# First layer's experts: where beta is added, and the order of relus and squares

## The diff under test

On ScalarE the two relus for the next group now stand ahead of a tile's squares, and the copies of the transposed weights stand after the squares of the fourth tile (`i == 3`). On TensorE the transposes follow the fourth tile, the products with beta for groups 0 and 1 follow the fifth, those for groups 2 and 3 the eighth. On VectorE the first two beta groups are added to `h` after the second pair of tiles, the other two after the fourth pair. `weighted_rows` takes the groups as an argument; its other caller passes all of them.

```diff
--- before.py
+++ after.py
@@ -677,14 +677,14 @@
             nc.scalar.activation(sm[:, 1, :], sm[:, 0, :], ACT.Exp).then_inc(exp0_act, 1)
             for i in I:
                 g, j = i // GT, i % GT
-                if i == 1:
+                if g + 1 < NG:
+                    hidden0(g + 1, 2 * j)
+                    hidden0(g + 1, 2 * j + 1)
+                squares(i)
+                if i == 3:
                     for c in G:
                         src = tr.full(act, ("combT0", c))
                         nc.scalar.copy(combT[0:E0, c * GC:(c + 1) * GC], src[0:E0, :]).then_inc(tr.emptied, 1)
-                squares(i)
-                if g + 1 < NG:
-                    hidden0(g + 1, 2 * j)
-                    hidden0(g + 1, 2 * j + 1)
                 if i > GT and j == 1:
                     root(V_D, g - 1)
 
@@ -1088,13 +1088,19 @@
 
             for n in range(4):
                 take_z(n)
-            for g in G:
-                s = slice(g * GT, (g + 1) * GT)
-                src = tr.full(dve, ("beta0", g)).rearrange("p (i f) -> p i f", i=GT)
-                nc.vector.tensor_tensor(h[:, s, :], src, h[:, s, :], ALU.add).then_inc(tr.emptied, 1)
-            tr.taken(dve, ("beta0", NG - 1))
+            def add_beta(groups):
+                for g in groups:
+                    s = slice(g * GT, (g + 1) * GT)
+                    src = tr.full(dve, ("beta0", g)).rearrange("p (i f) -> p i f", i=GT)
+                    nc.vector.tensor_tensor(h[:, s, :], src, h[:, s, :], ALU.add).then_inc(tr.emptied, 1)
+                tr.taken(dve, ("beta0", groups[-1]))
+
             for i in range(0, NT, 2):
                 add_tiles(i)
+                if i == 2:
+                    add_beta((0, 1))
+                if i == 6:
+                    add_beta((2, 3))
                 if i % GT:
                     stats(h, i // GT)
                 elif i:
@@ -1439,11 +1445,10 @@
                         ins = nc.tensor.transpose(dst[0:n, j * P:(j + 1) * P], comb[:, g * GT + j, 0:n], ident[:])
                     ins.then_inc(tr.filled, 1)
 
-            def weighted_rows(queue, key, ckey, n, w):
+            def weighted_rows(queue, key, ckey, n, w, groups):
 
                 tr.taken(pe, (ckey, NG - 1))
-                for g in G:
-                    tr.taken(pe, (ckey, g))
+                for g in groups:
                     dst = queue.fill(pe, (key, g))
                     for j in range(GT):
                         i = g * GT + j
@@ -1498,9 +1503,12 @@
                     if g + 1 < NG:
                         hidden0(g + 1, 2 * j)
                         hidden0(g + 1, 2 * j + 1)
-                    if g * GT + j == 1:
+                    if g * GT + j == 3:
                         combine_transposed("combT0", E0, comb0_ready)
-                        weighted_rows(tr, "beta0", "combT0", E0, w_beta)
+                    if g * GT + j == 4:
+                        weighted_rows(tr, "beta0", "combT0", E0, w_beta, (0, 1))
+                    if g * GT + j == 7:
+                        weighted_rows(tr, "beta0", "combT0", E0, w_beta, (2, 3))
 
             def project(g):
                 tr.taken(pe, ("xT_d", g))
@@ -1665,7 +1673,7 @@
             shared1(3, 0)
             shared1(3, 1)
             combine_transposed("combT1", ES, comb1_ready)
-            weighted_rows(tm, "b2", "combT1", ES, w_b2)
+            weighted_rows(tm, "b2", "combT1", ES, w_b2, G)
 
             pe.wait_ge(tr.emptied, len(tr.at))
             pe.wait_ge(expert_ready, 1)
```

## What the kernel has to compute

```python
logits = xf @ Wg
topv, topi = jax.lax.top_k(logits, TOP_K)          # TOP_K = 2
gate_w = jax.nn.softmax(topv, axis=-1)
h = jax.nn.relu(jnp.einsum('td,edh->teh', xf, W1) + b1[None])
y = jnp.einsum('teh,ehd->ted', h, W2) + b2[None]
mu = jnp.mean(y, axis=-1, keepdims=True)
var = jnp.mean((y - mu) ** 2, axis=-1, keepdims=True)
y = (y - mu) / jnp.sqrt(var + EPS) * gamma[None] + beta[None]
y_sel = jnp.take_along_axis(y, topi[:, :, None], axis=1)
out = jnp.sum(gate_w[:, :, None] * y_sel, axis=1)
```

## The kernel as it stood

| | |
|---|---|
| time, median of 3 runs | 556.64 us (556.52 to 561.61) |
| profiled execution, its own time | 561.13 us |
| its span | 559.2 us |
| mean granted clock of TensorE | 0.898 |

### One profiled run, no edit

One profiled execution on the slowest core, in us unless ns is written; L12 is line 12 of the kernel. 1 busy time (PEld: TensorE's weight loads), 2 busy tenths in 40 slices (PEclk: granted clock), 3 DMA queues, 4 the chain that ended last, 5 costly groups with the idle time before them and its releaser, 6 DMA issues.

```text
span 559.2 us, 10170 instructions
## 1 busy us (share of the span) xinstructions
PE 470.7 (84%) x2884; PEld 361.2 (65%) x2884; DVE 330.8 (59%) x1119; ACT 279.9 (50%) x892; POOL 182.0 (33%) x188
## 2 busy tenths in 40 slices
PE   5679996898979877657998999979999999999900
PEld 3434433566648655645656586669999999999800
DVE  1792667668626879997179955024555555555406
ACT  4442976643555668532114773315556556656500
POOL 6620000000000000002100006777777777777740
PEclk9969997799977989965995999988999999999965
DMA  6560000000000000384000202222122222111137
GB/s 205 150 212 0 1 0 1 1 1 0 2 0 1 1 2 0 115 370 192 2 0 2 84 2 49 59 58 60 55 59 56 55 58 54 57 54 55 53 114 294
DMA packets 11713, 35.44 MB, mean 63 GB/s; under 512 B 4721, under 2 KB 5451, under 8 KB 11147
## 3 DMA queue, kind: packets, MB, share of 16 engines
q1 hardware_dynamic: 5451, 20.23, 9.7%
q0 software_dynamic: 6208, 14.55, 9.3%
HBM read 27.36 MB, written 7.41 MB: 62 GB/s over the span
## 4 chain that ended last, share of the span: by engine, by line
PE 61%; DVE 17%; ACT 8%; POOL 5%; issue 4%; DMA 3%; SPq 0%; DVEq 0%; POOLq 0%
PE pst L1292 47%; PE pst L1643 4%; POOL sb_work L460 3%; DVE sb_bn L783 2%; PE pst L1466 2%; ACT sb_sq L655 2%; PE pst L1535 2%; POOL ys L496 2%; DVE sb_x_row L797 2%; DVE sb_early L1060 2%; DMA sb_late<-ys 2%; DVE sb_h L1081 2%; PE pst L1677 1%; ACT sb_work L645 1%; DVE sb_late L1081 1%
## 5 line engine op out<-in xcount | busy, mean ns | idle before, releaser
L760 ACT ACTIVATE sb_sq<-pst,sb_b1T 128x128 f32<-128x128 f32 x316 | 90.1, 368 | 68.9 <-PE pst L1292 68.9
L1292 PE MATMUL pst<-sb_xT,sb_zc 128*128 128x128 f32 x632 | 85.5, 279 | 1.9 <-DVE sb_xT L1263 1.9
L1292 PE MATMUL pst<-sb_work,sb_sq 128*128 x632 | 83.8, 276 | 0.4 <-ACT sb_sq L760 0.4
L487 POOL DMA_INDIRECT sb_area<-rows,sb_row_list x56 | 54.7, 976 | 86.8 <-DVE sb_row_list L1225 70.0
L1292 PEld LDWEIGHTS pst<-sb_xT,sb_zc 128*128 128x128 f32 x632 | 78.2, 195 | 3.1 <-issue 2.3
L1292 PEld LDWEIGHTS pst<-sb_work,sb_sq 128*128 128x128 f32 x632 | 76.9, 192 | 0.7 <-issue 0.6
L475 POOL TENSOR_TENSOR sb_h<-sb_h,sb_row 128x512 f32<-128x512 f32 x4 | 5.0, 1262 | 219.2 <-DVE sb_x_row L797 219.2
L1292 PE MATMUL pst<-sb_xT,sb_w_e 128*128 128x512 f32 x128 | 65.9, 643 | 5.2 <-ACT sb_work L645 4.6
L496 POOL DMA_INDIRECT ys<-sb_area,sb_dest_list x56 | 54.6, 975 | 17.1 <-issue 9.8
L1261 DVE COPY sb_zc<-sb_early 128x512 f32 x79 | 34.9, 442 | 36.5 <-issue 29.6
L655 ACT ACTIVATE sb_sq<-pst 128x128 f32<-128x128 f32 x128 | 33.4, 280 | 24.3 <-DVE sb_early L1060 24.3
(11 more groups left out here) (284 smaller groups left out, 818.0 us busy)
## 6 DMA issues: line engine op xcount, KB each, us to landing
sb_work<-in_ffn_w SPq DMA_DIRECT2D x1, 4096.0 KB, 14.3
sb_early<-in_ffn_w SPq DMA_DIRECT2D x1, 4096.0 KB, 12.4
sb_late<-ys SPq DMA_DIRECT2D x4, 512.0 KB, 6.7
sb_row<-in_rows SPq DMA_DIRECT2D x1, 1216.0 KB, 7.7
rows<-sb_x_row SPq DMA_DIRECT2D x1, 1152.0 KB, 4.2
sb_w_e<-in_moe_w SPq DMA_DIRECT2D x2, 512.0 KB
sb_w_e<-in_ffn_w SPq DMA_DIRECT2D x2, 512.0 KB, 3.9
sb_xT<-ys SPq DMA_DIRECT2D x2, 512.0 KB, 7.9
```

The lines of the kernel that those rows point to most:

```text
L487: pool.indirect_dma_start(out=xin(n), out_offset=None, in_=rows_dram[0:T, :], in_offset=bass.IndirectOffsetOnAxis(ap=row_list[:, n:n + 1], ...
L760: ins = nc.scalar.activation(hT[:, n % 2, f, :], bank[4 + n % 2][:, f * P:(f + 1) * P], ACT.Gelu, bias=b1T[:, bass.ds(e * FC + f, 1)])
L1292: return nc.tensor.matmul(out_, lhsT, rhs, start=start, stop=stop)
```

## A guess before measuring

VectorE was taken to bound the expert stage's start, waiting for beta in `h`; 11 us gained, 5.5 lost, 2.8 of adds and 3 gained made about 6 us, so 550.5 us, range 545.5 to 554.5.

## On the chip

New time over old: 0.9848, so faster.

The change takes the kernel from 556.64 us to a median of 549.76 us in four runs (548.02 to 551.28); four runs of the kernel before had a median of 559.12 us beside it. The ratio is 0.9848, 95% interval 0.9803 to 0.9894. The profiled execution took 549.25 us, its span is 547.4 us.

A forecast was written before the change was run, and what follows sets the result against it.

The forecast's parts named there:

- VectorE starts near 162.3, some 11 us earlier: Head of the expert stage: with beta moved away, the first pair needs only the roots of tiles 0 and 1.
- 5 to 6 us more: Behind the head: TensorE stops in the transposes, beta products precede tile 5's, so VectorE waits 5 to 6 us more.
- perhaps 3 us come back: At the groups' first tiles: relus ahead of squares end TensorE's 5.7 us of waits, giving VectorE perhaps 3 us.
- The sum: Whole stage: 11 us gained, 5.5 lost, 2.8 of adds, 3 gained, about 6 us, with nothing behind hiding it.
- The way to slower: Late combine copies lower TensorE's clock and waiting relus delay squares: 8 us beyond the loss, 559 us; chance of slower 0.04.

## Review

### Why the prediction came out as it did

The main cause of the gain is the order on ScalarE: two relus ahead of a tile's squares. With that part alone the kernel took 550.2 us (ratio 0.9859, 0.9782 to 0.9935), with the whole change 549.76 us (0.9848, 0.9803 to 0.9894), and with beta moved alone 556.94 us, no change (0.9981, 0.9942 to 1.0021). In the traces the expert stage took 92.23 us before, 83.51 with the whole change, 83.11 with the relus alone and 92.19 with beta moved alone. The prediction had the time right (550.5 us against 549.76) and put most of the gain in the wrong place.

- **"VectorE starts near 162.3, some 11 us earlier": right.** Counted from the stage's beginning, the first pair of tiles starts 11.00 us earlier, held by the squares and the root of the second tile, as said. But these 11 us are no gain of the whole stage: with beta moved alone the head is as short (7.91 us), and the second, the fourth and the sixth pair lose what it gained. And with the relus ahead and beta left where it was, the first pair starts 6.58 us earlier too, because the hidden products ahead of the transposes no longer wait for ScalarE.
- **"5 to 6 us more" of waits behind the transposes and beta products: the mechanism was right and the size near.** The second pair became 6.34 us longer: two adds took 1.29 us, and the waits for outputs grew from 1.80 to 6.58 us. Leaving beta out took 9.58 us off the changed stage, more than the 5.5 of waits and 2.8 of adds that the prediction charged for it, since without it VectorE no longer waits for any output behind the head. In the traces nearly half of it was one order: with the first two copies of the weights ahead of the fourth tile's squares the stage was 4.73 us shorter still (547.11 us, a median 2.65 us lower), and then the moved beta was worth 4.33 us of stage over the relus alone.
- **"perhaps 3 us come back" through the relus: the term that was mis-sized.** It counted TensorE's 5.7 us of waits at the groups' first tiles only. The waits of the hidden products for their banks are not in it; the stage of the kernel before has three of them:

```profile
PE pst L1292 <- ACT sb_work L645: 4.6, 3, 2.7
```

With the relus ahead, beta moved or not, the trace has none. The order is worth 8.7 us of the stage when beta has been moved (92.19 to 83.51, 6.30 of it in the fourth pair) and 9.1 when it has not (92.23 to 83.11, 6.58 of it in the head). The hidden products have two banks; a relu behind the squares ties TensorE to VectorE's takings, as the squares need them, and one ahead of them lets TensorE run a tile ahead.
- **The sum: errors that cancel.** By the prediction beta's place was worth 11 less 5.5 less 2.8, so 2.7 us, and the relus 3. Measured, beta's place is worth 0.04 us by itself and costs 0.40 with the relus ahead (one trace each; the times, 549.76 against 550.2 us, don't tell these two apart), and the relus give the rest. The forecast gain was about 6 us and the stage gained 8.72, and nothing behind the stage hid it, as said. That the time came out so near is in part luck: the forecast counted from 556.64 us, a median of three runs, where the four runs beside the changed kernel had 559.12.
- **The way to slower** existed in small: TensorE stopped for 3.72 us in the transposes, and in the stretch from 170 to 180 us its granted clock was 0.82. ScalarE did come to wait for the hidden products ahead of its relus, 10.7 us in the stage; with beta left out it still waited 4.4 us for them, and no pair was late. Together it didn't reach the 8 us beyond the loss that the prediction gave it.

The Trainium skill's page "Perfetto Trace Analysis", section "Identifying Performance Opportunities", says of gaps that recur on the engine that should be saturated that they can mean too little buffer space for the next tile. The traces bear out the mechanism (TensorE waits three times, 7.3 us in all, for banks that relus had not emptied, when beta is moved alone) and show another cure: the same two banks, emptied earlier by the order of the engine that empties them, left no such wait in the whole change. More banks were not tried.

### What to carry to other kernels

When an engine drains two kinds of banks, put first the drain whose input is ready and whose bank holds the producer up, and behind it the one that waits for a third engine; here that order was worth about 9 us, and moving 9 us of TensorE's work off the head of the stage nothing, as it was first placed; where the work lands, and in which order its banks are emptied there, decides what the move is worth. A long wait at the head says where time is lost, and not that the work in front of it has to move: ask first why that work comes so late. Price two edits of one change apart, each alone, before their gains are added.

### What the runs showed of the hardware

A stop of TensorE could cost more than its own length, by the clock. With beta moved alone, after it had stood 2.27 us for relus, 16 products with beta took 3.78 us, and the mean granted clock from 186 to 200 us was 0.69, between its two levels; with the whole change, where TensorE was busy throughout that stretch at 1.00, the upper level of 2.4 GHz, the same 16 took 2.05 us. Not every stop did this: in the first of these two traces the four hidden products behind a stop of 2.66 us took 1.98 us, and behind an equally long stop in the kernel before 3.78 us. The rows, beta moved alone and then the whole change (columns as in the windows above):

```profile
186.00:200.00 14.00, 11.73 (x52) 9.38 (x51) 9.91 (x33) 8.02 (x46) 0.00 (x0) 0.69 0.01 2
```

```profile
186.00:200.00 14.00, 14.00 (x85) 10.36 (x84) 13.72 (x44) 11.03 (x59) 0.00 (x0) 1.00 0.01 2
```

Code that no kernel here changes took 150.2 to 154.3 us in the six traces up to the stage, about half of what the whole change brings; so the stage's own length, though read from one trace of each kernel, is the finer measure. In two of them the granted clock from 20 to 40 us was 0.81 (before) and 1.00 (beta moved alone).
